# Weights of the next stage loaded two tiles ahead of a stage boundary, and the wait for the last stores moved behind it

## The chip, the cores and the metric

One Trainium2 chip, one of its cores. The metric is the device time of one execution in microseconds. The kernel before was run three times: 1140.16, 1136.02 and 1138.78, median 1138.78 us.

## The reference

A gated cross-attention block with a mixture-of-experts FFN behind it, all float32, on x of 64 x 64 x 256 (4096 tokens of 256 channels).

```python
x = x + tanh(g_xattn) * attention(layernorm(x), ctx)      # 16 query heads, 4 key heads of 128,
                                                          # RMS-normed q and k, 64 x 64 scores each
xf = layernorm(x)
router = xf @ gate_w.T; top 2 of 8 experts by softmax
y = sum over the two: p_e * (silu(xf @ fc1_e.T) * (xf @ fc2_e.T)) @ proj_e.T       # 176 hidden
shared = (silu(xf @ shared_fc1.T) * (xf @ shared_fc2.T)) @ shared_proj.T            # 704 hidden
x = x + tanh(g_ffn) * (y + sigmoid(xf @ shared_gate_w.T) * shared)
```

## The kernel before

The program has two stages, `attention_pass` and `ffn_pass`. Each is one block with a program for each engine, written out by hand in the order in which the engine runs it; engines meet only in semaphores. A block closes with a barrier of all engines: each one drains, and none begins the next block before all have come. The profile puts the barrier's instructions on line 78, the `with` statement of `attention_pass`.

**Attention stage.** The tokens are cut into T = 32 tiles of 128. `turns` (from line 205) calls `step(k, p, t)` for t = 0 to 33: four steps written out, a loop, and four written out again (t = 30 to 33). Step t does the projections of tile t, the softmax and output of tile t - 1 and the second layernorm of tile t - 2. SP is the engine that issues nearly all DMAs. Its step (from line 269) loads tile t + 2, clears a part of `sorted_x` and loads the residual input `xr` after x1 of an earlier tile is there (lines 276 to 279), and stores the results of tile t - 2 after they are ready: x1 and the normalised tile to `x_scratch` (284, 285), its transposed high and low parts to `x2h` and `x2l` (286, 288). Behind the last step SP issues the eight loads of `raw_fc` (line 295, 128 KB each: the first four of six chunks of the weights shared_fc1 and shared_fc2), waits for them, and then for the clearing and for all stores (lines 296 to 300):

```python
            sp.wait_ge(raw_fc_in, RAW_CHUNKS * 32)
            sp.wait_ge(cleared, 16 * T)
            for p in range(2):
                sp.wait_ge(x1_out[p], 32 * T // 2)
                sp.wait_ge(x2_out[p], 32 * T // 2)
```

`raw_fc` is a tile that both stages hold. At the start of the attention stage it serves as a staging buffer for raw Wq and Wo (`stage`, `load_piece`); `raw_l` counts the five pieces of weights that have been split.

**FFN stage.** Its start is the prep: TensorE transposes the raw shared weights (line 1564 for fc1 and fc2, 1572 for the projection), ScalarE copies the high part out of PSUM (1218, `w_h`, `wp_h`), VectorE subtracts to get the low part (1351, `w_l`, `wp_l`). Between these, VectorE does the routing in small operations (1313 to 1332), with one exponent on ScalarE (1214). SP (from line 1107) loads shared_proj, the last two chunks of raw_fc (`load_fc`, 1088), the first group's tokens (`load_tokens`, 1052, from x2h and x2l) and its x1 (`load_job`, 1061), and then waits for the prep. Eight groups of 512 tokens go through the shared FFN. In group 0 (from 774.25 us) VectorE also works out the row (`slot`) that each token takes in the order by expert. With `slot` GpSimd writes the normalised tokens to `sorted_x` in 64 indirect DMAs (1197), each from `xrow`, which SP loads from `x_scratch` (1104) as buffers come free; TensorE has groups 0 to 3 and the expert weights' transposes beside that. Then come the expert matmuls over 36 pairs of blocks (`raw_p` <- `sorted_x`, line 1130), and groups 4 to 7 with the gathered expert outputs.

Of the kernel before, what the change touches and what calls it, by code (L numbers as in the profile page):

```python
# [27 lines left out]
P = 128  # L28
# [20 lines left out]
RAW_CHUNKS = 4  # L49
# [17 lines left out]
def attention_pass(nc, ins, kept, scratch):  # L67
# [10 lines left out]
    with ExitStack() as es:  # L78
# [3 lines left out]
        def sem(name):  # L82
            return es.enter_context(nc.semaphore(name))
# [86 lines left out]
        xn2_ready, x2_turned, x2_copied, x2_high, x2_split = (  # L170
            sem("xn2_ready"), sem("x2_turned"), sem("x2_copied"), sem("x2_high"), sem("x2_split"))
        lg_done, lg_taken = sem("lg_done"), sem("lg_taken")
        raw_fc_in = sem("raw_fc_in")
        zeros_ready, cleared = sem("zeros_ready"), sem("cleared")
        x1_out = [sem(f"x1_out{i}") for i in range(2)]
        x2_out = [sem(f"x2_out{i}") for i in range(2)]

        stage = [qk[:, 0:QF], kept["raw_fc"][:, :, :, :].rearrange("p r f c -> p (r f c)"), es.enter_context(nc.sbuf_tensor("stage", [P, QF], F32))[:, :]]
# [29 lines left out]
        def at(k, p, ahead):  # L209

            q = p + ahead
            return k + q // 2, q % 2
# [13 lines left out]
        def has(t, ahead):  # L226

            return not isinstance(t, int) or 0 <= t + ahead < T
# [3 lines left out]
        @block.sync  # L232
        def _(sp):
            def load_tile(k, p, t):
                rows = bass.ds(t * P, P)
                sp.dma_start(xt[:, p, :], x_tok[rows, :]).then_inc(x_in[p], 16)
                sp.dma_start(ct[:, p, :], ctx_tok[rows, :]).then_inc(x_in[p], 16)

            def load_piece(n):
                s = stage_of[n]  # L240
                earlier = [m for m in range(n) if stage_of[m] == s]
                if earlier:
                    sp.wait_ge(raw_l, earlier[-1] + 1)
                for part, src in pieces[n][3]:
                    sp.dma_start(part(stage[s]), src).then_inc(raw_in[s], 16)

            load_tile(0, 0, 0)
            for n in range(WO_FIRST):
                load_piece(n)
            load_tile(0, 1, 1)  # L250
            at_col = 0
            for b in (ins["bq"], ins["bk"], ins["bv"]):
                n = b.shape[0]
                sp.dma_start(bias[:, at_col:at_col + n], b.partition_broadcast(P)).then_inc(bias_in, 16)
                at_col += n
            sp.dma_start(mask[0:SEQ, :], ins["mask"][0, :, :]).then_inc(consts_in, 16)
            sp.dma_start(mask[SEQ:P, :], ins["mask"][0, :, :]).then_inc(consts_in, 16)
            for n, w in enumerate((ins["qn"], ins["kn"])):
                sp.dma_start(norm_rows[:, n, :], w.partition_broadcast(P)).then_inc(consts_in, 16)
                sp.dma_start(norm_cols[:, n:n + 1], w.rearrange("(p a) -> p a", a=1)).then_inc(consts_in, 16)  # L260
            sp.dma_start(gate_rows[0:NE, :], ins["gate_w"]).then_inc(consts_in, 16)
            sp.dma_start(gate_rows[NE:NE + 1, :], ins["shared_gate_w"]).then_inc(consts_in, 16)
            for n, g in enumerate((ins["g_xattn"], ins["g_ffn"])):
                sp.dma_start(kept["gates"][:, n:n + 1], g.partition_broadcast(P)).then_inc(consts_in, 16)
            for n in range(WO_FIRST, len(pieces)):
                load_piece(n)

            def step(k, p, t):
                if has(t, 2):

                    wait_for(sp, xn_ready, t + 1)
                    wait_for(sp, x_turned, t + 1)
                    load_tile(*at(k, p, 2), t + 2)
                if has(t, 0):

                    sp.dma_start(sorted_x[bass.ds(t * (ZP * ZC // C), ZP * ZC // C), :].rearrange(
                        "(p a) c -> p (a c)", p=ZP), zeros[:, :]).then_inc(cleared, 16)
                    wait_for(sp, x1_ready, t - 1)
                    sp.dma_start(xr[:, p, :], x_tok[bass.ds(t * P, P), :]).then_inc(xr_in[p], 16)
                if has(t, -2):  # L280
                    cols = bass.ds(t * P - 2 * P, P)
                    sp.wait_ge(x1_ready, t - 1)
                    sp.wait_ge(x2_split, t - 1)
                    sp.dma_start(x1_dram[cols, :], x1[:, p, :]).then_inc(x1_out[p], 16)
                    sp.dma_start(x2_dram[cols, :], xn2[:, p, :]).then_inc(x1_out[p], 16)
                    sp.dma_start(x2h_dram[:, :, cols].rearrange("k p n -> p k n"),
                                 x2_h[:, p, :, :].bitcast(F32)).then_inc(x2_out[p], 16)
                    sp.dma_start(x2l_dram[:, :, cols].rearrange("k p n -> p k n"),
                                 x2_l[:, p, :, :].bitcast(F32)).then_inc(x2_out[p], 16)

            sp.wait_ge(zeros_ready, 1)
            turns(step)(sp)
            for c in range(RAW_CHUNKS):
                for f, w in enumerate((ins["shared_fc1"], ins["shared_fc2"])):
                    sp.dma_start(kept["raw_fc"][:, c, f, :], w[c * P:(c + 1) * P, :]).then_inc(raw_fc_in, 16)
            sp.wait_ge(raw_fc_in, RAW_CHUNKS * 32)
            sp.wait_ge(cleared, 16 * T)
            for p in range(2):
                sp.wait_ge(x1_out[p], 32 * T // 2)
                sp.wait_ge(x2_out[p], 32 * T // 2)  # L300

        @block.gpsimd
        def _(pool):
# [547 lines left out]
def ffn_pass(nc, ins, kept, scratch, out):  # L851
# [18 lines left out]
    with ExitStack() as es:  # L870
# [3 lines left out]
        def sem(name):  # L874
            return es.enter_context(nc.semaphore(name))
# [45 lines left out]
        XR = 4  # L921
# [24 lines left out]
        hits_ready, counted = sem("hits_ready"), sem("counted")  # L946
        slots_ready, experts_ready = sem("slots_ready"), sem("experts_ready")
        xrow_in = [sem(f"xrow_in{i}") for i in range(XR)]
        xrow_out = [sem(f"xrow_out{i}") for i in range(XR)]
        xg_in = [sem(f"xg_in{i}") for i in range(2)]  # L950
        xy_in = [sem(f"xy_in{i}") for i in range(4)]
        xy_out = [sem(f"xy_out{i}") for i in range(4)]
# [9 lines left out]
        b_turned, b_high, b_low = sem("b_turned"), sem("b_high"), sem("b_low")  # L962
        b_done, b_taken = sem("b_done"), sem("b_taken")
        b_out = [sem(f"b_out{i}") for i in range(2)]
        y_in = [sem(f"y_in{i}") for i in range(2 * NG)]

        prep = [("fc", c) for c in range(SH_CHUNKS)]
# [74 lines left out]
        def uses(k, q, width, lag):  # L1043

            return k * (width // 2) + (q - lag) // 2

        def load_tokens(queue, n):
            cols = slice(n * GROUP, (n + 1) * GROUP)
            if n >= 2:
                queue.wait_ge(h2_done, (n - 1) * SH_CHUNKS)  # L1050
            for dst, src in ((xg_h, x2h_dram), (xg_l, x2l_dram)):
                queue.dma_start(dst[:, n % 2, :, :].bitcast(F32), src[:, :, cols].rearrange("k p n -> p k n")
                                ).then_inc(xg_in[n % 2], 16)
# [45 lines left out]
        def _(sp):  # L1099
# [7 lines left out]
            sp.dma_start(raw_sp, ins["shared_proj"].rearrange("(k p) f -> p k f", p=P)).then_inc(sp_in, 16)  # L1107
            for c in range(RAW, SH_CHUNKS):
                load_fc(sp, c)
            load_tokens(sp, 0)  # L1110
            load_job(sp, 0)
            sp.wait_ge(prep_turned, SH_CHUNKS)
# [97 lines left out]
        def _(act):  # L1210
            act.activation(col["sig"][:, :].unsqueeze(2), logits[:, :, NE:NE + 1], ACT.Exp, scale=-1.0
                           ).then_inc(gate_exp, 1)
            act.wait_ge(route, 2)
            act.activation(weight[:, :, :], weight[:, :, :], ACT.Exp).then_inc(route_exp, 1)
            for n in range(len(prep)):
                act.wait_ge(prep_turned, n + 1)
                for src, dst in prep_views(n, 0):
                    ins_ = act.activation(dst, src, ACT.Copy)
                ins_.then_inc(prep_high, 1)
# [333 lines left out]
        def _(pe):  # L1553
            for n, (kind, c) in enumerate(prep):
                if n >= 4:
                    pe.wait_ge(prep_low, n - 3)
                if kind == "fc":
                    if c >= RAW:
                        pe.wait_ge(fc_in[c % RAW], c // RAW * 32)
                    r = rows_of(c)  # L1560
                    for m in range(2 * KC):
                        f, kc = m // KC, m % KC
                        at_ = m * P if c < FULL else kc * P + f * HALF
                        ins_ = pe.transpose(ps[:, n % 4, at_:at_ + r], raw_fc[0:r, c % RAW, f, kc * P:(kc + 1) * P],
                                            ident[0:r, 0:r])
                else:
                    pe.wait_ge(sp_in, 16)
                    for i, m in enumerate(c):
                        r = rows_of(m)
                        for kc in range(KC):  # L1570
                            at_ = i * C + kc * P
                            ins_ = pe.transpose(ps[0:r, n % 4, at_:at_ + P], raw_sp[:, kc, m * P:m * P + r], ident[:, :])
                ins_.then_inc(prep_turned, 1)
# [158 lines left out]
def flamingo_block(nc, x, ctx_2048, mask, g_xattn, g_ffn, Wq, bq, Wk, bk, Wv, bv, Wo, qn_w, kn_w, gate_w,  # L1732
# [17 lines left out]
    with ExitStack() as es:  # L1750
        kept = {name: es.enter_context(nc.sbuf_tensor(name, shape, F32)) for name, shape in (
            ("ident", [P, P]), ("logits", [P, N // P, NE + 1]), ("gates", [P, 2]), ("tanh_g", [P, 2]),
            ("rank", [P, NE]), ("raw_fc", [P, RAW_CHUNKS, 2, C]))}
        attention_pass(nc, ins, kept, scratch)
        ffn_pass(nc, ins, kept, scratch, out)

# [27 lines left out]
```

## Time and profile before

| | us |
|---|---|
| runs | 1140.16, 1136.02, 1138.78 |
| median | 1138.78 |
| the profiled execution | 1137.97 |
| its span, first to last instruction | 1136.2 |
| TensorE busy | 1082.6 (95%) |
| VectorE / ScalarE / GpSimd busy | 828.5 / 680.6 / 683.7 |
| attention stage, from the span's start to the barrier | 0 to 760.5 |
| prep and routing | 760.6 to 774.2 |
| FFN groups 0 to 3, scatter | 774.25 to 889 |
| expert pairs and groups 4 to 7 | 889 to 1136 |

### The profile page before, as it was taken

What the parts mean: (1) busy time and instruction counts of PE and PEld (TensorE: products, weight loads), DVE (VectorE), ACT (ScalarE), POOL (GpSimd) and SP (SyncE); (2) the same over time, 40 slices, a digit from 0 to 9 for tenths busy, and PEclk for the clock granted to TensorE, in tenths of its full rate; (3) what the DMA queues carried; (4) which work ended last, traced back from release to release, by engine and by line L of the source; (5) the groups of instructions that cost most, each with busy time, mean ns of one, the idle gap of its engine ahead of it and who ended that gap; (6) DMA issues with size and microseconds to landing.
All of it is one profiled execution on the core that took longest, in us unless ns stands there. A gap on an engine that the chain in (4) does not pass through costs nothing. (4 is left out here: it accounts for less than half of the span.)

```text
span 1136.2 us, 27442 instructions
## 1 busy us (share of the span) xinstructions
PE 1082.6 (95%) x8498; PEld 958.0 (84%) x8499; DVE 828.5 (73%) x1718; ACT 680.6 (60%) x2324; POOL 683.7 (60%) x881
## 2 busy tenths in 40 slices
PE   5799999999999999999999999858999899999997
PEld 3698888889888888888888888747877899998886
DVE  5888888887888888788878878637545666564667
ACT  5666776777677677767767776613344455554322
POOL 3577777777678778777777786621777000002775
PEclk9899999999999999999999999868999999999999
DMA  8111121121112112111211111136677344445664
GB/s 292 42 45 49 56 70 47 43 76 47 47 47 76 43 47 65 59 47 43 81 43 47 61 53 39 34 113 193 209 256 246 118 135 133 129 129 177 210 208 148
DMA packets 103137, 113.72 MB, mean 100 GB/s; under 512 B 10154, under 2 KB 90419, under 8 KB 102707
## 3 DMA queue, kind: packets, MB, share of 16 engines
q1 hardware_dynamic: 89650, 87.89, 24.7%
q0 software_dynamic: 6144, 16.79, 4.5%
q10 hardware_dynamic: 7296, 8.46, 2.5%
q8 instruction: 26, 0.43, 0.2%
q14 instruction: 21, 0.16, 0.0%
HBM read 62.76 MB, written 50.33 MB: 100 GB/s over the span
## 5 line engine op out<-in xcount | busy, mean ns | idle before, releaser
L399 ACT ACTIVATE sq_junk<-qk 128x128 bf16<-128x128 f32 x640 | 189.0, 299 | 57.8 <-DVE qk L541 57.7
L1205 POOL DMA_INDIRECT ex_all<-sorted_y,slot x64 | 67.1, 1048 | 177.1 <-DMA sorted_y<-raw_p 157.9
L343 POOL TENSOR_TENSOR rnorm<-meansq,neg_half 128x4 f32<-128x4 f32 x160 | 161.7, 1011 | 12.6
L62 PE MATMUL yb<-wo_h,ot_h 128*128 128x256 f32 x512 | 155.3, 303 | 0.0
L64 PE MATMUL yb<-wo_h,ot_l 128*128 128x256 f32 x512 | 144.7, 283 | 0.0
L63 PE MATMUL yb<-wo_l,ot_h 128*128 128x256 f32 x512 | 144.6, 282 | 0.0
L348 POOL TENSOR_TENSOR qk<-qk,rnorm 128x512 f32<-128x512 f32 x128 | 133.2, 1040 | 10.0
L528 DVE TENSOR_TENSOR qt_l<-turn,qt_h 128x512 f16<-128x512 f32 x128 | 85.6, 689 | 63.3 <-ACT qt_h L489 63.0
L399 ACT ACTIVATION_READ_ACCUMULATOR sq_junk<-qk 128x1 f32 x640 | 121.2, 189 | 0.0
L325 POOL TENSOR_TENSOR probs<-probs,row_max 128x512 f32<-128x512 f32 x64 | 68.9, 1076 | 84.9 <-DVE row_max L565 84.9
L541 DVE TENSOR_TENSOR qk<-work,bias 128x512 f32<-128x512 f32 x160 | 105.9, 678 | 18.2 <-PE work L64 18.2
L62 PE MATMUL work<-wq_h,xc_h 128*128 128x512 f32 x256 | 104.7, 409 | 1.5 <-DVE wq_l L504 1.5
L414 ACT ACTIVATE probs<-probs 128x512 f32<-128x512 f32 x64 | 40.0, 625 | 106.4 <-POOL probs L325 106.4
L63 PE MATMUL work<-wq_l,xc_h 128*128 128x512 f32 x256 | 101.8, 398 | 0.0
L64 PE MATMUL work<-wq_h,xc_l 128*128 128x512 f32 x256 | 101.7, 397 | 0.0
L332 POOL TENSOR_TENSOR probs<-probs,row_inv 128x512 f32<-128x512 f32 x64 | 66.8, 1044 | 57.2 <-DVE row_inv L550 57.2
L722 PE MATMUL turn<-ident,qk 128*128 128x128 f32 x640 | 96.4, 282 | 4.2 <-DVE xc_l L523 3.2
L62 PEld LDWEIGHTS yb<-wo_h,ot_h 128*128 128x128 f32 x512 | 97.7, 191 | 0.6 <-issue 0.5
L63 PEld LDWEIGHTS yb<-wo_l,ot_h 128*128 128x128 f32 x512 | 98.0, 191 | 0.0
L64 PEld LDWEIGHTS yb<-wo_h,ot_l 128*128 128x128 f32 x512 | 97.4, 190 | 0.0
L489 ACT ACTIVATE qt_h<-turn 128x512 f16<-128x512 f32 x128 | 72.9, 594 | 35.8 <-PE turn L722 35.8
L1197 POOL DMA_INDIRECT sorted_x<-xrow,slot x64 | 64.2, 1004 | 49.8 <-DVE slot L1421 24.7
(217 smaller groups left out, 3412.4 us busy)
## 6 DMA issues: line engine op xcount, KB each, us to landing
sorted_x<-zeros SPq DMA_DIRECT2D x32, 288.0 KB, 2.7
raw_p<-sorted_x SPq DMA_DIRECT2D x36, 256.0 KB, 2.7
sorted_y<-raw_p SPq DMA_DIRECT2D x36, 256.0 KB, 2.2
xt<-in_x_dram SPq DMA_DIRECT2D x32, 128.0 KB, 2.2
ct<-in_ctx_dram SPq DMA_DIRECT2D x32, 128.0 KB, 2.2
xr<-in_x_dram SPq DMA_DIRECT2D x32, 128.0 KB, 2.0
x_scratch<-x SPq DMA_DIRECT2D x32, 128.0 KB, 1.7
x_scratch<-xn SPq DMA_DIRECT2D x32, 128.0 KB, 1.8
```

The lines of the kernel that those rows point to most:

```text
L62: eng.matmul(out, stat_hi, mov_hi, start=first, stop=False)
L63: eng.matmul(out, stat_hi, mov_lo, start=False, stop=False)
L64: return eng.matmul(out, stat_lo, mov_hi, start=False, stop=last)
L325: pool.tensor_tensor(probs[:, heads, :], probs[:, heads, :], row_max[:, heads].unsqueeze(2).broadcast_to([P, Q8, SEQ]), ALU.subtract).then ...
L343: pool.tensor_tensor(rnorm[:, s], meansq[:, s], neg_half[:, s], ALU.pow).then_inc(rn_ready, 1)
L348: pool.tensor_tensor(part, part, rnorm[:, s].unsqueeze(2).broadcast_to([P, 4, HD]), ALU.mult).then_inc(normed, 1)
L399: ins_ = act.activation(sq_junk[:, col:col + HD], qk[:, col:col + HD], ACT.Square, scale=1.0 / QK_GAIN, accum_out=sumsq[:, 4 * j + h:4 * j ...
L489: act.activation(qt_h[:, :, 4 * j:4 * j + 4, :], turn[:, 1 - j % 2, :].rearrange("p (h b n) -> p b h n", h=4, b=2), ACT.Copy).then_inc(qk_ ...
L528: dve.tensor_tensor(qt_l[:, :, 4 * j:4 * j + 4, :], turn[:, 1 - j % 2, :].rearrange("p (h b n) -> p b h n", h=4, b=2), qt_h[:, :, 4 * j:4 ...
L541: dve.tensor_tensor(dst, work[:, bank_of[j], :], bias[:, col:col + BANK], ALU.add).then_inc(proj_taken, 1)
L722: ins_ = pe.transpose(turn[:, bank, i * P:i * P + P], qk[:, col + i * HD:col + (i + 1) * HD], ident[:, :])
L1205: pool.indirect_dma_start(picked[:, t, s, :], None, sorted_y, bass.IndirectOffsetOnAxis(ap=slot[:, s, t:t + 1], axis=0)).then_inc(y_in[t / ...
```

## The change

The eight loads of `raw_fc` are issued in SP's step t = T - 2 = 30, behind a wait for all five pieces' split, and not behind the last step. SP's waits at the end of the attention stage are gone. The wait for `raw_fc` stands on TensorE ahead of the first transpose; the waits for the clearing and the stores are in a new function that SP calls ahead of its first `load_tokens` and ScalarE ahead of its first prep copy. The semaphores concerned, and two sets of the FFN stage (`y_in`, `xrow_out`), are made outside both stages.

```diff
@@ attention_pass
-        raw_fc_in = sem("raw_fc_in")
-        zeros_ready, cleared = sem("zeros_ready"), sem("cleared")
-        x1_out = [sem(f"x1_out{i}") for i in range(2)]
-        x2_out = [sem(f"x2_out{i}") for i in range(2)]
+        zeros_ready = sem("zeros_ready")
+        raw_fc_in, cleared, x1_out, x2_out = kept["raw_fc_in"], kept["cleared"], kept["x1_out"], kept["x2_out"]
@@ SP's step
                     load_tile(*at(k, p, 2), t + 2)
+                if isinstance(t, int) and t == T - 2:
+                    sp.wait_ge(raw_l, len(pieces))
+                    for c in range(RAW_CHUNKS):
+                        for f, w in enumerate((ins["shared_fc1"], ins["shared_fc2"])):
+                            sp.dma_start(kept["raw_fc"][:, c, f, :], w[c * P:(c + 1) * P, :]).then_inc(raw_fc_in, 16)
                 if has(t, 0):
@@ SP, behind the last step
             turns(step)(sp)
-            for c in range(RAW_CHUNKS):
-                for f, w in enumerate((ins["shared_fc1"], ins["shared_fc2"])):
-                    sp.dma_start(kept["raw_fc"][:, c, f, :], w[c * P:(c + 1) * P, :]).then_inc(raw_fc_in, 16)
-            sp.wait_ge(raw_fc_in, RAW_CHUNKS * 32)
-            sp.wait_ge(cleared, 16 * T)
-            for p in range(2):
-                sp.wait_ge(x1_out[p], 32 * T // 2)
-                sp.wait_ge(x2_out[p], 32 * T // 2)
@@ ffn_pass
-        xrow_out = [sem(f"xrow_out{i}") for i in range(XR)]
+        xrow_out = kept["xrow_out"]
-        y_in = [sem(f"y_in{i}") for i in range(2 * NG)]
+        y_in = kept["y_in"]
+        def attention_stored(eng):
+            eng.wait_ge(kept["cleared"], 16 * T)
+            for p in range(2):
+                eng.wait_ge(kept["x1_out"][p], 16 * T)
+                eng.wait_ge(kept["x2_out"][p], 16 * T)
@@ SP
             for c in range(RAW, SH_CHUNKS):
                 load_fc(sp, c)
+            attention_stored(sp)
             load_tokens(sp, 0)
@@ ScalarE
             act.activation(weight[:, :, :], weight[:, :, :], ACT.Exp).then_inc(route_exp, 1)
+            attention_stored(act)
             for n in range(len(prep)):
@@ TensorE
+                if n == 0:
+                    pe.wait_ge(kept["raw_fc_in"], RAW * 32)
                 if kind == "fc":
```

## Rows read from the trace of the kernel before

**Rows 1.** Busy time by stretch, TensorE: stretch, its length, busy (instructions), clock, DMA share, GB/s

```profile
400.00:600.00 200.00, 200.00 (x1749) 1.00 0.18 55
736.00:744.00 8.00, 8.00 (x47) 0.50 0.21 66
754.00:760.00 6.00, 0.00 (x0) 0.50 0.77 221
```

**Rows 2.** Who waited for whom, 752 to 764 us: total us, times, longest

```profile
PE ps L1564 <- PEq L78: 7.3, 1, 7.3
...
DVE w_l L1351 <- ACT w_h L1218: 1.0, 1, 1.0
```

**Rows 3.** The instructions of line 78: duration ns min/median/max, first and last start us

```profile
L78 PEldq DRAIN  x1: 1065/1065/1065, 752.3 to 752.3; - x1
L78 ACTq DRAIN  x1: 207/207/207, 753.3 to 753.3; - x1
L78 SPq COMPARE_BRANCH  x1: 38/38/38, 760.2 to 760.2; - x1
L78 SPq DRAIN  x1: 13/13/13, 760.3 to 760.3; - x1
...
L78 PEldq EVENT_SEMAPHORE  x1: 51/51/51, 760.5 to 760.5; - x1
```

**Rows 4.** Timeline of SP around the boundary: start, duration, instruction

```profile
753.64 0.50 SPq L288 DMA_DIRECT2D x2l_scratch<-x_l  x1
754.18 3.83 SPq L295 DMA_DIRECT2D raw_fc<-in_L_ffn_shared_fc_dram  x8
...
763.77 0.59 SPq L1052 DMA_DIRECT2D xg_h<-x2h_scratch  x1
```

**Rows 5.** DMA from 740 to 762 us: the queue that moved packets, issues with landing

```profile
q1 hardware_dynamic: 2001, 1.62, 25.9%
...
raw_fc<-in_L_ffn_shared_fc_dram SPq DMA_DIRECT2D x9, 128.0 KB, 2.3
raw_p<-n_L_ffn_shared_proj_dram SPq DMA_DIRECT2D x1, 704.0 KB, 5.1
...
x2l_scratch<-x_l SPq DMA_DIRECT2D x1, 128.0 KB, 2.0
```

**Rows 6.** Timeline behind the barrier, 760 to 764 us

```profile
760.62 3.65 PE L1564 MATMUL ps<-ident,raw_fc 128*128 128x128 f32 x16 [7.34 <-PEq L78]
...
762.78 0.42 ACT L1214 ACTIVATE weight<-weight 128x256 f32<-128x256 f32 x1 [1.92 <-DVE weight L1314]
763.10 2.04 ACT L1218 ACTIVATE w_h<-ps 128x512 fp32r<-128x512 f32 x4
```

**Rows 7.** Timeline of SP behind step 29 of the attention stage

```profile
674.46 0.35 SPq L276 DMA_DIRECT2D sorted_x<-zeros  x1
685.00 0.37 SPq L279 DMA_DIRECT2D xr<-in_x_dram  x1
```

**Rows 8.** Timeline of ScalarE at 561 us, around the three waits ahead of line 408

```profile
561.07 0.19 ACT L399 ACTIVATION_READ_ACCUMULATOR sq_junk<-qk 128x1 f32 x1
561.21 0.60 ACT L408 ACTIVATE pt_h<-turn 128x512 fp32r<-128x512 f32 x1
```

**Rows 9.** TensorE by stretch, columns as in rows 1: two dense starts, the prep, group 0

```profile
48.00:50.00 2.00, 2.00 (x8) 0.50 0.00 0
50.00:52.00 2.00, 2.00 (x10) 0.65 0.00 0
...
768.00:774.25 6.25, 2.44 (x11) 0.52 0.98 305
774.25:778.25 4.00, 4.00 (x9) 0.50 0.83 235
778.25:793.70 15.45, 15.45 (x80) 0.99 0.46 146
```

**Rows 10.** Line 1197, the scatter on GpSimd: what it waited for (us, times)

```profile
  DMA xrow<-x_scratch: 7.4, 5
```

More of the change, by code:

```diff
@@ L1753, in flamingo_block @@
             ("rank", [P, NE]), ("raw_fc", [P, RAW_CHUNKS, 2, C]))}
+        kept.update({name: es.enter_context(nc.semaphore(name)) for name in ("raw_fc_in", "cleared")})
+        kept.update({name: [es.enter_context(nc.semaphore(f"{name}{i}")) for i in range(2)]
+                     for name in ("x1_out", "x2_out")})
+        kept["y_in"] = [es.enter_context(nc.semaphore(f"y_in{i}")) for i in range(N // P // 2)]
+        kept["xrow_out"] = [es.enter_context(nc.semaphore(f"xrow_out{i}")) for i in range(4)]
         attention_pass(nc, ins, kept, scratch)
```

## The prediction

> **What bounds the kernel now.** I read the profile in four steps. First TensorE's busy time and granted clock by stretch. In the loop of the attention stage TensorE is busy in 200.00 of 200 us at clock 1.00, and in group 0 in 15.45 of 15.45 [rows 1, 9]; between them, from 754 to 760, it is busy in 0.00 of 6 us [rows 1]. That hole is the boundary of the two stages. Second, who waited for whom there: TensorE's first transpose of the FFN stage ends a wait of 7.3 us on an instruction of line 78 [rows 2], which is the barrier that closes the attention stage. Third, the barrier's own instructions [rows 3]: TensorE drains from 752.3 for 1.065 us, ScalarE from 753.3 for 0.207 us, and SP only at 760.3. So SP holds the barrier for the last 6.8 us, alone. Fourth, what SP does until then [rows 4]: the last store's issue ends at 754.14, eight loads of raw_fc are issued from 754.18 to 758.01, and then nothing until its branch at 760.2: the time in which the last load lands (2.3 us from issue [rows 5]). The next stage's first transpose follows at 760.62 [rows 6]. All of this lies on the path, since nothing of the second stage can pass the barrier.
>
> **The change, part by part.** (1) *The eight loads leave the end of SP's program, and its last waits go.* Behind the issue of the last store (754.14) SP has only its branch, drain and barrier instructions. From the branch to the first transpose the trace has 760.2 to 760.62, 0.42 us. So SP's branch would stand at about 754.18 and the transpose at 754.60: **6.02 us earlier**. Of these, 3.83 us are the issues and 2.2 us the wait for landing. What is late next: ScalarE's drain ended at 753.5 and TensorE's at 753.4 [rows 3], so SP stays the last to arrive, by 0.7 us, and that part of its lateness is not touched.
>
> (2) *The loads in their new place*, SP's step 30. Behind step 29 SP goes on at once with the clearing of sorted_x at 674.46, and then waits until 685.00 for x1 of tile 29 [rows 7]. Eight issues, 3.83 us by the row of today, move the clearing to about 678.3, and 6.3 us of SP's wait are left: nothing behind it is late, cost 0. Without this cover the input xr and the stores of tile 28 would come up to 3.8 us later. The added wait on raw_l is for splits made in step 0, as was the last use of raw_fc for Wq and Wo: 0. The 1 MB now moves while SP waits, and no compute engine waits for a DMA there.
>
> (3) *The wait for the stores moves behind the barrier*, to two engines. On SP it stands ahead of load_tokens, issued at 763.77 now [rows 4] and so at about 757.8 then. On ScalarE it stands between the exponent of line 1214 (762.78 to 763.20 [rows 6], 756.8 to 757.2 then) and the first prep copy. The last store is issued at 753.64 for 0.50 us [rows 4] and lands 2.0 us after [rows 5], at 755.6, or 756.1 counted from the issue's end. Both waiters come over 1 us later, so routing on VectorE, which ScalarE waits for anyway, hides the stores. What stays is ScalarE's time for five waits that are met. It is on the path: VectorE's first w_l waits 1.0 us for ScalarE's w_h [rows 2], and all prep copies stand behind that. No row shows such a wait alone. Bounds: at least nothing, if they are handled while the exponent runs (the copy starts at 763.10, before its end at 763.20); at most 0.05 us each, 0.26 for five: a semaphore instruction of TensorE's queue took 0.051 us [rows 3], and the three waits ahead of line 408 with the step from the instruction before took 0.14 us together, 561.07 to 561.21 [rows 8]. Two rows near the upper end, one fact for the lower: I take **0.15 us**. The five waits on SP lie beside TensorE's prep: 0. TensorE's one added wait was met at about 680, and has cover: 16 transposes, four prep steps, take 3.65 us from 760.62, so the first step ends near 761.5, and ScalarE's copy starts at 763.10 [rows 6]: 0.
>
> (4) *Semaphores held by both stages* add no instruction: 0. *Code:* from 740 to 762 only the data queue moved packets [rows 5], no instruction queue, so the wait did not hide code loading: 0.
>
> (5) *TensorE's clock in group 0.* Group 0 starts at 774.25 at the low level (1.2 GHz; clock 0.50 for 4.00 us), then has 0.99 [rows 9]. TensorE's rest at the barrier shrinks from 7.3 to 1.3 us, but the lightly loaded prep (2.44 of 6.25 us busy [rows 9]) stays between, so I take 0. Bounds: from a dense start to the rise, the trace has 4.0 us here, 3.4 us from 48 us on (0.50, then 0.65 over 2 us, so 1.4 us of it low [rows 9]) and at most 8 us (clock 0.50 in all of 736 to 744 [rows 1]). A low stretch of X us costs X/2 against the high level. Were the clock up from the start, 4.0/2 = 2.0 us would be gained; did it rise only after 8 us, (8 - 4)/2 = 2.0 us would be lost. The Trainium skill (TensorE: Matmul & The Clock Gate, Part 1) says that the monitor behind this clock runs free of the kernel, so that one kernel meets the rise at different points in different runs. By that rule this term is a draw in every run, before and after, and its middle is 0.
>
> **Sum.** 6.02 less 0.15 is 5.87 us. The profiled execution took 1137.97 us (span 1136.2, and 1.8 around it): 1132.1. It lies 0.81 below the median of the three runs, 1138.78, from which the sum gives 1132.9. The median of all four executions is 1138.4, and from it I forecast **1132.5 us**. That the gain arrives whole rests on what stands behind the barrier: routing, prep, group 0 up to slot, 64 scatters, expert pairs, groups 4 to 7, each hanging on the one before; none is tied to a time from launch.
>
> **The rivals.** *A. SP's drain lasts until its DMAs have landed.* In the profile it took 13 ns [rows 3], but with nothing in flight; now four stores would be. Held to 755.6 to 756.1, the barrier would come 1.4 to 1.9 us later: gain 4.2, **1134.2**. Against it: nothing in the source asks the drain to wait, and no row shows it. 0.06.
>
> *B. The stores' wait is exposed on ScalarE.* The load of shared_proj (704 KB, 5.1 us to landing [rows 5]) would start right behind the last stores and share the DMA engines with them. If the last store landed only with it, at 754.6 + 5.1 = 759.7, ScalarE would stand from 757.2: 2.5 us, gain 3.4, **1135.0**. Against it: those stores had 1 MB of loads directly behind them [rows 4] and still landed in 2.0 us. The Trainium skill (DMA: Bandwidth & Descriptors, Queues, rings and completion order) says that completion is not first in, first out for an issuing engine, yet that an increment waits only for earlier writes; by the first half B is possible, by the second a later load cannot hold the stores back. 0.05.
>
> *C. The gain does not reach the end.* The barrier moves, but the scatter's waits for row loads, 7.4 us in five [rows 10], grow by as much: **1138.4**. For it: SP, GpSimd and the DMA queue feed each other there, so small shifts matter. Against it: all three start from the same barrier. 0.06.
>
> *D. Slower: the clock stays low through group 0.* Place: 778.25 to 793.7, today 15.45 us of dense work at the high level [rows 9]; at the low one it takes up to 15.4 us more: **1147.9**. It turns the sign once 5.87 us more of it run at the low level, so if dense work goes 4 + 2 x 5.87 = 15.7 us without a rise. For it: the rest ahead of the prep changes, and in the prep the clock did fall (0.52 from 768 [rows 9]). Against: nowhere did dense work wait beyond some 8 us. 0.03.
>
> **How the numbers follow.** The forecast has 0.80, A 0.06, B 0.05, C 0.06, D 0.03. A measurement of this kernel tells about 0.5%, 5.7 us, from no change, and 5.87 stands almost on that line. Within the forecast I give 0.57 to beyond it (the middle lies 0.2 us beyond, the clock term is even on both sides): 0.46 faster, 0.34 same. With A, B and C same is 0.51, and D is slower, 0.03. Range: half the spread of the runs is 2.1 us, and the clock term adds 2.0 on each side, 4.1 together. Below I take 3.5, as both ends seldom meet: 1129.0. Above I take 4.5, which holds A and B with their scatter: 1137.0. C for the most part and D are left out.
>
> **What would show it.** Right: the barrier at about 754.5, SP's drain the last by under 1 us; eight raw_fc issues between 674.2 and 678.3, and the next xr still near 685; TensorE's wait on the barrier near 1.3 us; the step from exponent to first copy longer by up to 0.3 us; group 0 near 768.4. Wrong: a barrier behind 755.5 (A); a ScalarE wait on a store ahead of the first copy (B); the barrier 6 us earlier but the end not (C); clock 0.50 beyond 8 us of group 0 (D); or tiles 29 to 31 that end later than today.

## The result, and the profile after

The changed kernel takes 1132.22 us, median of six runs (1131.59 to 1133.34), beside 1139.66 us, median of six runs of the kernel before (1136.02 to 1140.48): ratio 0.9944, 95% interval 0.9934 to 0.9954. The forecast was 1132.5 us, in a range of 1129.0 to 1137.0. The profiled execution took 1132.29 us with a span of 1130.5, 5.7 us shorter than that of before.

The timeline of SP, changed kernel. The first two lines are the loads in their new place and the clearing behind them, then the input load that waits for x1; the last two are the last store and the first issue behind the barrier.

```profile
676.18 3.69 SPq L276 DMA_DIRECT2D raw_fc<-in_L_ffn_shared_fc_dram  x8
679.92 0.43 SPq L279 DMA_DIRECT2D sorted_x<-zeros  x1
686.70 0.33 SPq L282 DMA_DIRECT2D xr<-in_x_dram  x1
...
754.26 0.50 SPq L291 DMA_DIRECT2D x2l_scratch<-x_l  x1
755.17 0.38 SPq L1108 DMA_DIRECT2D raw_p<-n_L_ffn_shared_proj_dram  x1
```

From the end of the last store's issue to the first issue behind the barrier it was 6.44 us [rows 4: 754.14; first issue at 760.58] and is 0.41 us (754.76 to 755.17). The eight issues stand in a gap of SP: the clearing ends at 680.35, and SP then waits 6.35 us for x1 anyway.

The barrier's instructions, changed kernel (duration in ns, start):

```profile
L78 PEldq DRAIN  x1: 657/657/657, 752.9 to 752.9; - x1
L78 ACTq DRAIN  x1: 206/206/206, 753.5 to 753.5; - x1
L78 SPq DRAIN  x1: 128/128/128, 754.8 to 754.8; - x1
```

SP is still the last, but by 1.1 us behind ScalarE's drain, where it was 6.8. Its drain takes 128 ns and not 13 [rows 3], now straight behind the issue of four stores that are still in flight.

The timeline behind the barrier, changed kernel:

```profile
755.22 3.65 PE L1569 MATMUL ps<-ident,raw_fc 128*128 128x128 f32 x16 [1.72 <-PEq L78]
...
757.38 0.42 ACT L1216 ACTIVATE weight<-weight 128x256 f32<-128x256 f32 x1 [1.92 <-DVE weight L1317]
757.70 2.04 ACT L1221 ACTIVATE w_h<-ps 128x512 fp32r<-128x512 f32 x4
```

TensorE's rest is 1.72 us, where it was 7.34 [rows 6]. From the exponent's start to the first copy's it is 0.32 us, as before [rows 6: 762.78, 763.10], with five waits between the two now.

TensorE by stretch, changed kernel (columns as in rows 1): the second dense start, the tail of the attention stage, the low stretch of group 0.

```profile
48.00:50.00 2.00, 1.51 (x6) 0.50 0.00 0
50.00:52.00 2.00, 2.00 (x7) 0.50 0.00 0
52.00:54.00 2.00, 2.00 (x15) 0.50 0.00 0
...
728.00:736.00 8.00, 3.54 (x42) 0.83 0.01 2
736.00:744.00 8.00, 7.40 (x45) 0.53 0.21 66
...
772.00:774.00 2.00, 2.00 (x6) 0.50 1.03 322
```

And the tail in the kernel before:

```profile
728.00:736.00 8.00, 3.20 (x25) 0.67 0.00 0
736.00:744.00 8.00, 8.00 (x47) 0.50 0.21 66
```

In the execution of the changed kernel the dense start came at 48.49 us (47.82 in the profile of before) and the clock stayed low until 54 us, where it had risen at 51.4 [rows 9]. The start 0.67 us later and half of the 1.9 us by which the low stretch is longer (5.5 for 3.6) make some 1.6 us, by estimate, and every later time of the attention stage lies about as much back: the store of tile 27, which is issued ahead of the moved loads, starts at 674.04, not at 672.32. The tail gives 1.1 us back. It does so before VectorE's last x (748.56, where it was 747.94), in the stretch in which the granted clock was 0.83 and 0.53 where it had been 0.67 and 0.50; behind it the two profiles keep their distance.

To compare executions one must therefore cut them at events. The cuts: the end of VectorE's last x_l; the first issue behind the barrier; the first matmul of group 0; the first load of raw_p from sorted_x (start of the expert pairs); the end of the span. Each entry is the difference of two starts (for x_l the end) in that kernel's timeline, in us; the last column is the span.

| profile | to last x_l | to behind the barrier | to group 0 | to the pairs | to the end | span |
|---|---|---|---|---|---|---|
| before | 752.20 | 8.38 | 13.67 | 111.90 | 250.05 | 1136.2 |
| changed | 752.83 | 2.34 | 13.68 | 111.55 | 250.10 | 1130.5 |
| difference | +0.63 | -6.04 | +0.01 | -0.35 | +0.05 | -5.7 |

### The profile page after: what moved, and what is told of

Same layout as the page of the kernel before. It is cut to its first block and busy times, and to the rows that moved or that the text cites. A ratio compares the mean times of both kernels' runs of the same rounds, so it can differ in the third digit from the quotient of the medians.

```text
span 1130.5 us, 27443 instructions
## 1 busy us (share of the span) xinstructions
PE 1082.4 (96%) x8498; PEld 957.9 (85%) x8499; DVE 829.3 (73%) x1718; ACT 681.0 (60%) x2324; POOL 683.8 (60%) x881
## 5 line engine op out<-in xcount | busy, mean ns | idle before, releaser
L1240 ACT ACTIVATE act_s<-ps 128x512 f32<-128x512 f32 (+1 forms) x48 | 28.7, 597 | 109.6 <-PE ps L64 109.6
```

## The experiments

All their profiles, cut in the same way:

| profile | to last x_l | to behind the barrier | to group 0 | to the pairs | to the end | span |
|---|---|---|---|---|---|---|
| before_again | 751.98 | 8.60 | 13.67 | 110.92 | 250.43 | 1135.6 |
| again | 752.87 | 2.35 | 13.66 | 111.38 | 250.44 | 1130.7 |
| after_again | 752.27 | 2.35 | 13.69 | 110.81 | 250.58 | 1129.7 |
| loads_only | 751.80 | 3.93 | 13.67 | 111.00 | 249.90 | 1130.3 |
| waits_only | 752.94 | 6.22 | 14.37 | 110.86 | 250.51 | 1134.9 |
| loads_twice | 751.80 | 14.13 | 13.67 | 112.17 | 250.93 | 1142.7 |
| dve_waits | 753.35 | 2.36 | 14.68 | 111.63 | 250.38 | 1132.4 |
| act_waits_x5 | 751.29 | 2.35 | 14.37 | 110.96 | 250.03 | 1129.0 |
| loads_last_gap | 751.29 | 2.34 | 13.68 | 111.52 | 249.97 | 1128.8 |
| stores_early | 751.51 | 1.57 | 13.67 | 110.62 | 250.53 | 1127.9 |

**The two halves of the change, each alone.** loads_only moves the loads and leaves SP's other waits at the end of the stage:

```diff
             turns(step)(sp)
+            sp.wait_ge(cleared, 16 * T)
+            for p in range(2):
+                sp.wait_ge(x1_out[p], 32 * T // 2)
+                sp.wait_ge(x2_out[p], 32 * T // 2)
@@ ffn_pass, on SP and on ScalarE
-            attention_stored(...)
```

> The loads two tiles ahead, but SP waits for the clearing and the stores at the end of the attention stage as before, and the next stage has no such wait. Theory: SP now stands until the last store has landed, 2.0 us from its issue, so from the end of the last issue to the first transpose 0.46 + 1.4 to 1.9 us, 1.9 to 2.4 us in all; gain over the kernel before 4.1 to 4.6 us, ratio about 0.996. Rival (the landing was already covered by what other engines do before the barrier, so that moving the waits is worth nothing): 0.5 us at the boundary and the whole gain.

Measured: 1133.58 us, ratio 0.9966 (0.9954 to 0.9978). The timeline of SP, loads_only:

```profile
753.25 0.51 SPq L291 DMA_DIRECT2D x2l_scratch<-x_l  x1
755.73 0.38 SPq L1112 DMA_DIRECT2D raw_p<-n_L_ffn_shared_proj_dram  x1
```

From the issue's end (753.76) to behind the barrier it is 1.97 us, inside the 1.9 to 2.4 expected and 1.56 more than in the changed kernel. So, once the loads are gone, moving the waits is worth another 1.6 us, and the loads alone 4.5 us.

waits_only takes the loads back to the end of the stage, where nothing waits for them:

```diff
-                if isinstance(t, int) and t == T - 2:
-                    ...
             turns(step)(sp)
+            for c in range(RAW_CHUNKS):
+                for f, w in enumerate((ins["shared_fc1"], ins["shared_fc2"])):
+                    sp.dma_start(kept["raw_fc"][:, c, f, :], w[c * P:(c + 1) * P, :]).then_inc(raw_fc_in, 16)
```

> The loads stay behind the last step, but nothing waits for them or for the stores before the barrier (TensorE's first transpose waits for all eight loads, the two waits for the stores are in the next stage). Theory: the barrier still stands behind 8 issues, 3.8 us, and falls away only by the landing, 2.2 us: first instruction behind the barrier about 4.2 us after the last store's issue end, ratio about 0.998. TensorE's first transpose then waits for the landing, until about 6.4 us after that issue end, and ScalarE's first copy stands behind it by up to 0.3 us. Rival (issues cost nothing because the queue runs on beside the barrier): barrier at 0.5 us, with the transposes waiting for the loads, 6.4 us.

Measured: 1136.46 us, ratio 0.9979 (0.9970 to 0.9988). The timelines of SP, then of TensorE and ScalarE, waits_only:

```profile
754.39 0.50 SPq L286 DMA_DIRECT2D x2l_scratch<-x_l  x1
754.93 3.82 SPq L293 DMA_DIRECT2D raw_fc<-in_L_ffn_shared_fc_dram  x8
759.16 0.38 SPq L1106 DMA_DIRECT2D raw_p<-n_L_ffn_shared_proj_dram  x1
```

```profile
761.13 3.36 PE L1567 MATMUL ps<-ident,raw_fc 128*128 128x128 f32 x16 [7.11 <-DMA raw_fc<-in_L_ffn_shared_fc_dram]
```

```profile
762.37 0.60 ACT L1219 ACTIVATE w_h<-ps 128x512 fp32r<-128x512 f32 x1 [0.58 <-PE ps L1567]
```

The issues do hold the barrier: 4.27 us from the last store's issue end. TensorE then waits for the landing, until 6.24 us after that end, and ScalarE's copy for the transposes. Group 0 comes 14.37 us behind the barrier and not 13.67: I had expected up to 0.3 us there, it is 0.7. The first copy starts 1.24 us after the first transpose, at the low clock, where I had counted a quarter of the 3.65 us of sixteen, 0.9 us.

**The removed cost, doubled.** loads_twice is the kernel before with this at the end of the stage:

```diff
+            for _ in range(2):
                 ...
-            sp.wait_ge(raw_fc_in, RAW_CHUNKS * 32)
+                sp.wait_ge(raw_fc_in, (_ + 1) * RAW_CHUNKS * 32)
```

> The kernel before, with the eight loads at the end of the attention stage issued and waited for twice, one set after the other: the cost that the change removed, doubled. Theory (all time at the barrier reaches the end of the kernel): boundary longer by 6.0 us, span and time longer by 6.0 us, ratio 1.0053. Rival (part of a shift at the barrier is absorbed in the scatter or later): boundary +6.0 but the time up by clearly less, say 3 us.

Measured: 1144.58 us beside 1137.50, ratio 1.0066 (1.0049 to 1.0083), so 5.6 to 9.4 us. The barrier comes 5.75 us later than in the profile of before (14.13 less 8.38); the span is 6.5 us longer, and the 0.75 us beyond lies in the stretches to the pairs and to the end (+0.27 and +0.88), less 0.40 at the start. No part of the shift is seen to be absorbed. The two late stretches together take 363.10 us here and 360.90 to 362.01 in all other profiles; whether the 1.1 us beyond is chance, no run shows.

**ScalarE's waits, five times over.** act_waits_x5:

```diff
-            attention_stored(act)
+            for _ in range(5):
+                attention_stored(act)
```

> The changed kernel with the five waits for the stores on ScalarE made five times over, 25 waits that are all met. In the changed kernel's profile the exponent to first copy distance is 0.32 us, the same as without any wait. Theory A (a met wait is handled while the exponent runs and costs some 0.02 us of sequencer time): 25 waits take about 0.4 to 0.5 us, of which the 0.32 us and what the exponent leaves are covered; distance 0.32 to 0.7 us. Theory B (a met wait costs 0.05 us on the path, as first bounded): 1.0 to 1.3 us.

The kernel was executed once, in 1130.67 us; what follows is read from that profile. The timeline of ScalarE, act_waits_x5:

```profile
755.85 0.42 ACT L1216 ACTIVATE weight<-weight 128x256 f32<-128x256 f32 x1 [1.92 <-DVE weight L1318]
756.84 1.57 ACT L1222 ACTIVATE w_h<-ps 128x512 fp32r<-128x512 f32 x3 [0.57 <-PE ps L1570]
```

25 met waits fit into 0.99 us from start to start, so one takes at most 0.040 us; and 20 waits more than in the changed kernel cost 0.67 us, so one takes at least 0.034 us. Group 0 comes 0.69 us later (14.37 for 13.68), so the whole of it is on the path. That is more than theory A expected for 25 and just under theory B. But five of them, at most 0.20 us, fit into the 0.32 us that the pair of instructions takes without any: on the path they cost 0. The profile puts the 0.57 us of idleness down to the transposes, but those of the first prep step started at 753.68 and were long done: where the engine named was finished, the time is that of the waits themselves.

**The cover of the stores, taken away.** dve_waits puts the waits for the stores also ahead of VectorE's first memset:

```diff
+            attention_stored(dve)
             for z in zeros:
                 dve.memset(z, 0.0).then_inc(zeroed, 1)
```

> The changed kernel with the wait for the stores also at the very start of VectorE's program in the next stage, so without the cover of the routing work. Theory: the last store is seen as landed 2.0 us after its issue, counted from issue start or end, so VectorE's first memset starts 1.0 to 1.6 us after the barrier instead of 0.1, and group 0 and the end move by as much. Rival (stores land later, in company of the shared_proj load, which is issued right behind the barrier): 2 to 4 us.

The kernel was executed once, in 1134.16 us; what follows is read from that profile. The timelines of SP and VectorE, dve_waits:

```profile
755.71 0.38 SPq L1108 DMA_DIRECT2D raw_p<-n_L_ffn_shared_proj_dram  x1
```

```profile
756.98 0.27 DVE L1309 MEMSET wp_l<- 64x256 f32 x1 [3.62 <-DMA x2l_scratch<-x_l]
```

The last store was issued at 754.79 (its issue ended at 755.30), so it was seen at 756.98 at the latest, 2.2 us after its issue. The memset starts 1.27 us behind SP's first issue and not 0.12 (755.17 to 755.29 in the changed kernel), and group 0 comes 1.0 us later (14.68 for 13.68). In the changed kernel ScalarE comes to its waits at 757.38. The last store was issued at 754.26 and landed 2.0 us later by this row of the changed kernel's DMA view:

```profile
x2l_scratch<-x_l SPq DMA_DIRECT2D x1, 128.0 KB, 2.0
```

So it had been down for 1.1 us, or for 0.9 us if the 2.2 us of dve_waits are taken.

**Another place for the loads.** loads_last_gap:

```diff
-                if isinstance(t, int) and t == T - 2:
+                if isinstance(t, int) and t == T + 1:
```

> The changed kernel with the eight loads not in step 30 but in the last step, 33, ahead of its wait for x1: in the changed kernel SP stands there from 739.7 to 752.9 us with nothing to do. Theory (any place works in which SP waits anyway for longer than 3.8 us of issues and 2.3 us of landing): same time as the changed kernel within 0.1%, last stores at the same distance from VectorE's x_l, boundary 0.4 us. Rival (the place two tiles ahead matters, as the loads disturb the last stores or the tail's clock): over 1 us slower than the changed kernel.

Measured: 1131.99 us, ratio 0.9952 (0.9939 to 0.9965), beside 1132.02 for the changed kernel. The timeline of SP, loads_last_gap:

```profile
738.20 3.82 SPq L276 DMA_DIRECT2D raw_fc<-in_L_ffn_shared_fc_dram  x8
751.36 0.34 SPq L287 DMA_DIRECT2D x_scratch<-x  x1
```

The gap in the last step does as well as the one in step 30.

**Spread, and the same kernels again.** again and after_again are the changed kernel, before_again is the kernel before.

> The changed kernel once more, on one chip with three variants. Theory (the barrier moved 6.0 us, from the last store's issue end to the first transpose 6.48 us before and 0.46 us after, and nothing else changed; the rest of the difference is where the TensorE clock rises in each run): ratio to the kernel before 0.9935 to 0.9955, median 1131.5 to 1134, and the profile again has 0.46 us at the boundary and 13.63 us from first transpose to group 0. Rival (the change also frees something behind the barrier, worth some 1.5 us, since the medians of six runs lie 7.4 us apart and not 5.9): ratio under 0.9935 again, and a stretch behind the barrier that is shorter than before by over 1 us in the profile whatever the clock did.

> The kernel before against itself, for a second profile of it and for the spread. Theory (the stretches behind the barrier are the same in both kernels, and what differs between two profiles are draws: where the clock rises at the start and in group 0, and how long GpSimd waits for row loads in the scatter): ratio 1.000 within 0.001; boundary 6.4 us again; from barrier to group 0 13.67 us again; from group 0 to first scatter 19.4 to 20.4 us; from first to last scatter anywhere from 85.7 to 89.5 us. Rival (the early barrier shortens the scatter, 88.4 us before and 87.5 in the changed kernel): the scatter takes 88 us or more again.

> The changed kernel a third time, beside the kernel before against itself. Theory: boundary 0.4 us, ratio near 0.9945, scatter from 85.7 to 89.5 us like any other. Rival (the change frees 0.5 to 1 us more behind the barrier): ratio 0.994 or lower again and a scatter below 88 us again, while that of the kernel before lies above.

Measured: again 1131.33 us (before beside it 1138.11), ratio 0.9940 (0.9926 to 0.9954), 0.2 us below the median that I had expected at the least; after_again 1132.02 (before 1137.82), 0.9951 (0.9938 to 0.9964); before_again 1137.63, 1.0002 (0.9993 to 1.0011). The stretch from barrier to group 0 is 13.66 to 13.69 us in all five profiles of the two kernels. From first to last scatter it took 88.4 and 86.1 us in the kernel before, and 87.5, 87.5 and 88.7 in the changed one: no order between them. One expectation missed: before_again was to have 6.4 us again from the last store's issue end to the first issue behind the barrier, and has 6.65 (753.93 to 760.58), since the wait behind the eight issues lasted 0.2 us longer. Against this second profile of the kernel before, the boundary of the changed kernel is 6.25 us shorter and not 6.04 (8.60 less 2.35 in the table). The means of all runs are 1138.06 us over 58 of the kernel before and 1131.88 over 16 of the changed one, 6.18 us apart.

**A step further.** What holds the barrier now is that all four last stores are issued behind x_l. stores_early, in the last step only:

```diff
                     sp.wait_ge(x1_ready, t - 1)
-                    sp.wait_ge(x2_split, t - 1)
                     sp.dma_start(x1_dram[cols, :], ...)
+                    sp.wait_ge(xn2_ready, t - 1)
                     sp.dma_start(x2_dram[cols, :], ...)
+                    sp.wait_ge(x2_high, t - 1)
                     sp.dma_start(x2h_dram[:, :, cols]...)
+                    sp.wait_ge(x2_split, t - 1)
                     sp.dma_start(x2l_dram[:, :, cols]...)
```

> The changed kernel, and in the last step SP issues each of the four stores as its own data are there (x1 after x1_ready, the normalised tile after xn2_ready, the high part after x2_high, the low part after x2_split) instead of all four after x2_split. Theory: SP is the last to arrive at the barrier by about 1 us in the changed kernel; with one issue left behind x2_split it arrives before ScalarE, whose drain ends at about 753.7, so the first transpose comes 0.9 to 1.1 us earlier, 1.4 to 1.5 us after ScalarE's logits copy starts becomes 0.5 to 0.6. In the time 0.1%, too little to be told. Rival (the barrier needs about 1.5 us whoever comes last, since ScalarE, TensorE and SP all came within 1.3 us): unchanged at 755.2 - 752.9 = 2.3 us behind VectorE's x_l.

Measured: 1130.48 us (1129.63 to 1132.79), ratio to before 0.9940 (0.9927 to 0.9954), beside 0.9940 for the changed kernel: not told apart by time. The barrier's instructions and the timeline, stores_early:

```profile
L78 SPq DRAIN  x1: 128/128/128, 752.0 to 752.0; - x1
L78 ACTq DRAIN  x1: 208/208/208, 752.6 to 752.6; - x1
```

```profile
752.63 0.18 ACT L458 ACTIVATE logits<-yb 128x9 f32<-128x9 f32 x1 [1.57 <-PE yb L825]
753.08 0.38 SPq L1116 DMA_DIRECT2D raw_p<-n_L_ffn_shared_proj_dram  x1
```

SP now drains ahead of ScalarE, and the next stage starts 1.57 us behind x_l and not 2.35: 0.8 us, less than the 0.9 to 1.1 expected. ScalarE's copy of the last logits is what the barrier waits for, and 0.45 us from its start to the next stage is what one pays.

## Why the prediction was right, and where it was off

The mechanism held, and its size to within some 0.3 us. **(1)** The boundary was forecast 6.02 us shorter; it is 6.03 us by issues (6.44 to 0.41) and 6.04 by the cuts, and 6.25 against the second profile of the kernel before. What the forecast had as the parts, 3.83 us of issues and 2.2 us of landing, the two halves show: waits_only leaves 4.27 us, which is the issues and the 0.4 us of the barrier, and so frees 2.17. But a part that is freed need not be won: waits_only frees the landing at the barrier, and the transposes ask for it again, so that 0.70 of the 2.17 us are lost behind it. The loads had to be earlier for the rest to pay.

**(2)** The loads were costed at nothing with 6.3 us of SP's wait left behind them; 6.35 us are left (680.35 to 686.70). From the start of tile 27's store to that of the next xr it is 12.66 to 12.68 us in the three profiles of the changed kernel, and 12.67 and 12.68 in the two of the kernel before, so nothing behind the loads is late. The gap in the last step does as well.

**(3)** ScalarE's waits were costed at 0.15 us. This term was wrong, though small: it is 0. The price of a wait, 0.034 to 0.040 us, lies inside the bounds of 0 to 0.05; what I missed is that five of them fit beneath the exponent. The row that spoke for it (the copy starting before the exponent's end) was read as the lower bound and not as the likely case, and rows 8 were counted for the upper one, though there too the next instruction starts 0.14 us behind one that lasts 0.19 us, with three waits between. The stores themselves were covered as forecast, by 0.9 to 1.1 us; dve_waits shows the price without that cover, 1.0 us.

**(4)** The semaphores and the code, both taken at 0, were not tested apart; the stretch from the barrier to group 0, 13.67 us before and 13.68 behind the change, leaves nothing for them.

**(5)** The clock term was taken as 0 with 2 us on either side. By the granted clock in steps of half a microsecond, group 0 starts with 5.4 us at the low level in the profile of after and with 4.2 in that of before, and from group 0 to the first scatter it takes 20.03 and 19.48 us. In the other two profiles of the changed kernel these pairs are 5.2 and 19.98, and 3.8 and 19.30; in the other one of the kernel before 4.0 and 19.41. So the term can go either way within the bounds, and no effect of the change can be seen in it. The price of X/2 holds: over all twelve profiles the low stretch goes from 3.8 us (after_again) to 6.1 (dve_waits), 2.3 more, and the stretch to the scatter from 19.30 to 20.38, 1.1 more. The point of the rise at the start of the attention stage (51.4 or 54 us), which the prediction did not name as a draw, matters as much. Both points change from one execution of a kernel to the next. The rule of the Trainium skill (TensorE: Matmul & The Clock Gate, Part 1), that the monitor runs free of the kernel, agrees with that.

**The sum** was 5.87 us; between the profiled executions it is 5.7, between the means of all runs 6.18, between the first medians 7.4. The last owes over 1 us to the runs of the kernel before that stood beside it: their median was 1139.66 there, and 1138.11 and 1137.82 in the other two comparisons. I had put "same", within 0.5%, at 0.51 and "faster" at 0.46 with the forecast 0.2 us beyond the line; the first measured ratio is 0.56% and the two repetitions give 0.60 and 0.49%. The line runs through the effect (the first interval, 0.9934 to 0.9954, holds 0.995), and the pair of chances said no more than that. That the measured median, 1132.22 us, lies only 0.3 us from the forecast of 1132.5 is luck in part: single runs of the changed kernel went from 1130.81 to 1133.34 us, and their mean is 1131.88. The mean lies 0.6 us below the forecast, because the starting point, 1138.4, was 0.3 us above the mean of the kernel before and the gain was taken 0.3 us too small. Of these last, 0.15 us are the term of the waits.

**The signs.** SP's drain was to be the last by under 1 us and is so by 1.1; TensorE's wait was to be near 1.3 us and is 1.72; group 0 was to start near 768.4 us and starts at 768.85. One sign of being wrong did appear: tiles 29 to 31 end later than before (xr, which waits for x1 of tile 29, at 686.70 and not 685.00). It does not speak against the change, as tile 27's store, ahead of the loads, is just as late; a sign given as a clock time of one execution could not tell the two apart.

**The rivals.** A falls: SP's drain takes 128 ns with four stores in flight, and the barrier does not wait for their landing (in dve_waits the first issue behind it is at 755.71, and the last store was waited for until 756.98). B falls: beside the load of shared_proj the last store was seen within 2.2 us. The Trainium skill (DMA: Bandwidth & Descriptors, Queues, rings and completion order) says that a semaphore's increment lands only after every earlier write of its DMA engine. The trace agrees in that the later load of 704 KB did not hold the store's increment back; no run here shows one completion overtaking another. C falls: a barrier 5.75 us later makes the span 6.5 us longer, and 6.04 us earlier makes it 5.7 shorter. The scatter's waits for row loads did not grow either: 5.8 us in four in the changed kernel, where they were 7.4 in five [rows 10]. What the start of the pairs hangs on did change. The chain that ended last, first in the kernel before and then in the changed one:

```profile
882.13 3.87 DMA sorted_x<-xrow,slot
886.15 2.89 DMA raw_p<-sorted_x
```

```profile
879.73 0.60 PE ps L1645 x4
880.40 0.38 SPq L1132
880.83 4.53 DMA raw_p<-sorted_x
```

In the changed kernel it is the last transposes of expert weights on TensorE (line 1645), where in the kernel before it was the last scatter: two chains of nearly the same length, both started by the barrier. D falls: in none of the twelve profiles does group 0 start with more than 6.1 us at the low level.

## What to carry to other kernels

At a barrier, ask for each engine when it arrives and what its last instructions are for: what only the next stage needs can be issued in any earlier gap of that queue and waited for by the engine that uses it. Count the issues as well as the landing: here the eight issues took 3.8 us and the waiting behind them 2.2. A wait that moves behind the barrier costs nothing only if its engine is busy with, or waiting for, something else until the data are there; and loads left in front of the barrier with their wait moved behind it win only a part, as the first user asks for them at once.

## What the runs showed of the hardware

A met wait on ScalarE costs 0.034 to 0.040 us of its queue, and five vanish beneath an activation of 0.42 us. The profile's releaser for such a gap was an engine that had finished long before. SP's drain takes 0.13 us with stores in flight and 0.013 us where SP had waited for them, and does not wait for them itself. Where SP came last with nothing to wait for, the first issue behind the barrier followed the end of its last issue by 0.41 to 0.42 us in seven profiles. The last x_l ended between 751.29 and 753.35 us in the twelve profiles, in part by the point at which the clock had risen, so a gain of 6 us is read closely (6.04 and 6.25) between two events around it and only roughly (5.7 to 7.4) from whole times.
